# A vision tower on one core: the third stage's routing regrouped, and five program blocks made one

## The diff under test

- One block holds all five stages. Each stage is now a function that returns one function for each engine, and an engine goes on to its next stage without a common end.
- `qs`, `ks`, `vs` have two buffers, with semaphores by parity. Loads of attention wait for the stores that they read (`stored_for`) and no longer for all. `cs` holds the contexts of all units, with one semaphore per unit, so no store of contexts holds up the next ones. The banks' zeroing is moved before the last copy of values.
- In attention's last unit TensorE turns contexts of the third stage and projects the first ones (`mix_opening`).
- The third stage is written out in steps s = 0 to 10, with norm, transpose and gate lagging one and two steps. Routing is done for two groups, of six and of five units: softmax over the group, one transpose to rows of expert and tile, VectorE's eight-largest instruction, a ninth by a minimum over the rest, marks, a transpose back, and places by products with triangular and block masks. Tiles of the first group are gathered in the last step and after it, those of the second at the end.
- The normalized tokens overwrite `x1b`; the first expert's `w1` is split in the third stage on ScalarE and VectorE (before: ScalarE and GpSimd).
- The experts' slots are halved at the group border, 324 and 252 columns (before: 288 twice), and both layers go over halves first, then over rows of weights. The last stage's weights `spt` use the buffers of `cN`, are first loaded in the experts' stage, and later ones after the sum rather than before it.
- `over_units` writes out four units ahead of the loop (before: two), and all eight of attention.

```diff
-    for i in range(2):
-        body(i, i, 1)
+    for i in range(4):
+        body(i, i % 2, i // 2 + 1)
...
+        def stored_for(sp, a, done, each):
+            last = min((a * AB + AB - 1) // UB, NU - 1) if isinstance(a, int) else NU - 1
+            sp.wait_ge(done[0], (last // 2 + 1) * each)
+            sp.wait_ge(done[1], (last + 1) // 2 * each)
...
-                        if q == 0:
-                            dve.wait_ge(s_cst[par], (uses - 1) * CST + 16 * (1 - par))
...
+                def softmax_shift(g):
+                    n = len(GROUPS[g]) * 2
+                    dve.wait_ge(s_g, GROUPS[g][-1] + 1)
+                    logits = g_ps.rearrange("p (t e) -> p t e", e=E)[:, 2 * GROUPS[g][0]:2 * GROUPS[g][0] + n, :]
+                    nc.vector.tensor_reduce(gm[:, 0:n], logits, AX, ALU.max).then_inc(s_gm, 1)
...
+                def choose(g):
...
+                    for c in range(3):
+                        nc.vector.max(tg[:, c, :], Rg[:, c, :]).then_inc(s_top, 1)
+                    dve.wait_ge(s_top, 3 * g + 3)
+                    eighth = tg[:, :, 7]
+                    nc.vector.tensor_tensor(ag, Rg, eighth.unsqueeze(2).to_broadcast([n, 3, N]), ALU.is_ge).then_inc(s_ge, 1)
...
+                    nc.vector.tensor_reduce(c8[0:n], ag, AX, ALU.add).then_inc(s_cnt8, 1)
+                    nc.vector.scalar_tensor_tensor(out=rg, in0=ag, scalar=1.0, in1=Rg, op0=ALU.subtract,
+                                                   op1=ALU.mult).then_inc(s_rest, 1)
...
+                    for k, op in enumerate((ALU.is_gt, ALU.is_equal)):
+                        nc.vector.tensor_tensor(marks[0:n, k], Rg, ninth[0:n].unsqueeze(2).to_broadcast([n, 3, N]),
+                                                op).then_inc(s_mark, 1)
...
+                for s in range(NU):
+                    measure(s)
+                    if s >= 1:
+                        shift(s - 1)
+                    if s == GU + 2:
+                        softmax_divide(0)
+                    centre(s)
+                    if s == GU + 3:
+                        number(0)
+                    if s == NU - 1:
+                        hot(1)
+                    stream(s)
+                    if s == GU + 1:
+                        softmax_shift(0)
+                    if s == GU + 2:
+                        choose(0)
+                    if s == GU + 3:
+                        hot(0)
+                shift(NU - 1)
+                hot(2)
+                low_w1_first(0)
+                low_w1_first(1)
+                softmax_shift(1)
+                hot(3)
+                softmax_divide(1)
+                hot(4)
+                choose(1)
+                hot(5)
+                number(1)
...
+                def count(g):
...
+                    nc.tensor.matmul(cnt_ps[g][:, 0:n], low_of, mT[:, 0, 0:n], start=True, stop=True)
+                    nc.tensor.matmul(cnt_ps[g][:, GC:GC + n], blk_of, mT[:, 0, 0:n], start=True, stop=False)
+                    nc.tensor.matmul(cnt_ps[g][:, GC:GC + n], low_of, mT[:, 1, 0:n], start=False, stop=True).then_inc(s_cnt, 1)
...
+                def gather(t):
+                    pe.wait_ge(s_Sm, t + 1)
...
+                for s in range(NU):
+                    if s + 1 < NU:
+                        project(pe, s + 1)
+                    if s == 0:
+                        turn_context(pe, 2)
+                    if s >= 2:
+                        gate(s - 2)
+                    if s == GU + 2:
+                        rows_of_probs(0)
+                    if s == GU + 3:
+                        turn_marks(0)
+                        count(0)
+                    if s == NU - 1:
+                        gather(0)
+                        gather(1)
+                    if s >= 1:
+                        turn_normed(s - 1)
+                    if s + 3 < NU:
+                        turn_context(pe, s + 3)
...
+        with nc.allow_non_contiguous_dma(reason="bias columns"), nc.Block() as block:
+            @block.sync
+            def _(sp):
+                embed_sync(sp)
+                attend_sync(sp)
+                mix_sync(sp)
+                expert_sync(sp)
+                combine_sync(sp)
```

More of the change, by code:

```diff
@@ L37 @@
 TS = 3 * CAP
+NT = 2 * NU
+GU = (NU + 1) // 2
+GROUPS = (range(0, GU), range(GU, NU))
+HS = (2 * GU * TS, SLOTS - 2 * GU * TS)
 LN_EPS = 1e-5
@@ L72, in over_units @@
 def over_units(eng, body, units=NU):
-    for i in range(2):
-        body(i, i, 1)
[L78 to L82, removed]
+    for i in range(4):
+        body(i, i % 2, i // 2 + 1)
+    pairs = (units - 6) // 2 if units > AU else 0
+    if pairs:
+        with eng.Fori(0, pairs) as p:
+            body(p * 2 + 4, 0, p + 3)
+            body(p * 2 + 5, 1, p + 3)
+    for i in range(2 * pairs + 4, units):
         body(i, i % 2, i // 2 + 1)
@@ L171, in build @@
         stage = ExitStack()
-        qs = sb(stage, "qs", [P, KD, UT])
-        ks = sb(stage, "ks", [P, KD, UT])
-        vs = sb(stage, "vs", [TT, 2, D])
+        qs = [sb(stage, f"qs{k}", [P, KD, UT]) for k in range(2)]
+        ks = [sb(stage, f"ks{k}", [P, KD, UT]) for k in range(2)]
+        vs = [sb(stage, f"vs{k}", [TT, 2, D]) for k in range(2)]
+        pad = sb(stage, "pad", [T - B * N, D])
         qst = [sb(stage, f"qst{k}", [P, HEADS, N]) for k in range(2)]
@@ L187, in build @@
         s_T, s_Tc, s_PV, s_rc, s_ctx = sem("probs_turned"), sem("probsT_copied"), sem("PV_done"), sem("rec_done"), sem("ctx_done")
[L188 removed]
+        s_cst = [sem(f"ctx_stored{k}") for k in range(AU)]
         def load_qk(sp, i, par):
@@ L272, in build @@
             h_ps, x1T_ps, q_ps, k_ps, v_ps = bank[4], bank[5], bank[6], bank[7], bank[5]
[L274 to L287, removed]
-                        for h in range(KD):
[L289 to L361, removed]
-                            pe.wait_ge(s_wp, 6 * KD)
-                        pe.wait_ge(s_x1Tl, j + 1)
-                        for u in range(2):
@@ L544, in build, with body @@
-        with ExitStack() as ctx:
+                        last.then_inc(s_qk, 1)
+                def body(i, par, uses):
+                    lag = not (isinstance(i, int) and i == 0)
+                    pe.wait_ge(s_pTl, (i + 1) * 3)
+                    pe.wait_ge(s_h, i)
+                    for u in range(2):
+                        for k in range(KF):
+                            for a, b in PARTS:
+                                last = nc.tensor.matmul(h_ps[0:TT, u * D:(u + 1) * D], pT[a][:, k, u * TT:(u + 1) * TT],
+                                                        wT[b][:, k, :], start=(k == 0 and (a, b) == PARTS[0]),
+                                                        stop=(k == KF - 1 and (a, b) == PARTS[-1]))
+                    last.then_inc(s_hP, 1)
+                    if lag:
+                        turn_normed(i - 1)
+                    if not last_unit(i):
+                        patches(i + 1, 1 - par, uses + par)
+                    if lag:
+                        project(i - 1)
@@ new lines, in turn_context, with project @@
+            def turn_context(pe, i):
+                pe.wait_ge(s_c_in[i % 2], (i // 2 + 1) * 16)
+                pe.wait_ge(s_cTc, i)
+                for h in range(KD):
+                    for u in range(2):
+                        last = nc.tensor.transpose(cT_ps[:, h * UT + u * TT:h * UT + (u + 1) * TT],
+                                                   cN[i % 2][:, u, h * P:(h + 1) * P], ident[0:TT, 0:TT])
+                last.then_inc(s_cT, 1)
+            def project(pe, i):
+                pe.wait_ge(s_cTc, i + 1)
+                if i >= 2:
+                    pe.wait_ge(s_n1, (i - 1) * 2)
+                for u in range(2):
+                    for k in range(KD):
+                        nc.tensor.matmul(o_ps[i % 2][0:TT, u * D:(u + 1) * D], cT[i % 2][:, k, u * TT:(u + 1) * TT],
+                                         wo_s[:, k, :], start=(k == 0), stop=False)
+                    nc.tensor.matmul(o_ps[i % 2][0:TT, u * D:(u + 1) * D], ident[0:TT, 0:TT], x1b[:, 2 * i + u, :],
+                                     start=False, stop=True).then_inc(s_o, 1)
@@ new lines, in opening, with halves, sync @@
+            def opening(pe, q):
+                if q == 1:
+                    pe.wait_ge(s_sub, AU * AQ - 1)
+                    turn_context(pe, 0)
+                elif q == 2:
+                    project(pe, 0)
+                elif q == 3:
+                    turn_context(pe, 1)
+            def halves(ap):
+                return ap.rearrange("p (u e) -> p u e", u=2)
+            def sync(sp):
+                for i in range(NU - 2):
+                    sp.wait_ge(s_cT, i + 1)
+                    load_contexts(sp, i + 2)
+                    if i == 0:
+                        store_contexts(sp, attend_contexts, AU - 1)
+                    if i == 2:
```

(90 more changed lines are left out.)

1747 lines of the change are left out of this document (879 added, 868 removed).

## What the kernel has to compute

```python
h = einsum('bnf,df->bnd', patches(x), W) + b                       # 64 x 36 x 256
def attn(x):                                                       # x = layernorm(h)
    Q, K, V = (x @ w + b).reshape(B * 16, S, 16) ...
    ctx = softmax(Q K^T / 4) V ; out = ctx.reshape(B, S, 256) @ wo + bo + x
    return (out - mean) * rsqrt(var + 1e-5) * gamma + beta
h = h + attn(layernorm(h))
def ffn(x):                                                        # x = layernorm(h)
    probs = softmax(x @ gate_w)                                    # 8 experts
    top_p, top_idx = top_k(transpose(probs, (0, 2, 1)), 9)         # per image and expert
    y = (gelu(take(x, top_idx) @ w1[e]) @ w2[e]) * top_p[..., None]   # 256 -> 1024 -> 256
    return zeros.at[b, top_idx].add(y)
h = h + ffn(layernorm(h))
```

## The kernel as it stood

| | us |
|---|---|
| time, median of 3 (lowest, highest) | 640.09 (639.12, 640.8) |
| the profiled execution's own time | 634.33 |
| its span in the profile | 631.6 |
| TensorE (PE) busy | 540.3 (86%) |
| VectorE (DVE) busy | 445.8 (71%) |
| ScalarE (ACT) busy | 252.0 (40%) |
| GpSimd (POOL) busy | 252.0 (40%) |
| mean granted TensorE clock | 0.932 |

### One profiled run, no edit

How to read it: one execution, slowest core, us unless ns; L and a number is a source line. 1 busy time by engine, 2 the same in 40 slices (tenths; PEclk the granted TensorE clock), 3 DMA queues, 4 the chain that set the end, 5 groups by cost and what they waited for, 6 DMA issues and landing times. The chain is left out here.

```text
span 631.6 us, 13144 instructions
## 1 busy us (share of the span) xinstructions
PE 540.3 (86%) x4392; PEld 472.8 (75%) x4392; DVE 445.8 (71%) x1070; ACT 252.0 (40%) x560; POOL 252.0 (40%) x235
## 2 busy tenths in 40 slices
PE   3499989984799895788888667999999999999897
PEld 2499989874365464566666547999999999999885
DVE  2778878763587574378899656876968869688343
ACT  2224344430477562124433425362533625435132
POOL 2033323344698770133443353444635446354000
PEclk9789999997799897789999757999999999999999
DMA  5508586879657766711110002404224032220044
GB/s 171 160 15 119 126 121 120 119 91 120 111 72 96 94 89 84 180 35 39 42 36 24 26 12 79 133 3 134 66 66 132 3 130 66 66 66 1 25 127 129
DMA packets 138847, 52.60 MB, mean 83 GB/s; under 512 B 111544, under 2 KB 133308, under 8 KB 138812
## 3 DMA queue, kind: packets, MB, share of 16 engines
q1 hardware_dynamic: 136304, 50.10, 38.6%
q10 hardware_dynamic: 2508, 2.05, 1.1%
HBM read 37.99 MB, written 14.14 MB: 83 GB/s over the span
## 5 line engine op out<-in xcount | busy, mean ns | idle before, releaser
L1259 POOL TENSOR_TENSOR w_lo<-w2s,w_hi 128x256 fp32r<-128x256 f32 x64 | 55.0, 860 | 101.4 <-ACT w_hi L1243 101.4
L1290 DVE TENSOR_TENSOR hidden_lo<-hidden,hidden_hi 128x288 fp32r<-128x288 f32 x128 | 83.8, 659 | 0.0
L1217 PE MATMUL bank<-xin_hi,w_hi 128*128 128x288 f32 x256 | 77.1, 301 | 3.7 <-DVE xin_lo L1277 3.7
L1230 PE MATMUL bank<-hidden_hi,w_hi 128*128 128x288 f32 x256 | 76.8, 300 | 2.8 <-POOL w_lo L1259 1.9
L1217 PE MATMUL bank<-xin_hi,w_lo 128*128 128x288 f32 x256 | 76.7, 299 | 0.0
L1217 PE MATMUL bank<-xin_lo,w_hi 128*128 128x288 f32 x256 | 76.6, 299 | 0.0
L1230 PE MATMUL bank<-hidden_hi,w_lo 128*128 128x288 f32 x256 | 75.4, 295 | 0.0
L1230 PE MATMUL bank<-hidden_lo,w_hi 128*128 128x288 f32 x256 | 75.4, 294 | 0.0
L223 POOL TENSOR_TENSOR Kbd<-mk,Kc 128x1152 f32<-128x1152 f32 x32 | 67.8, 2151 | 18.1 <-ACT Kc L663 15.8
L1249 ACT ACTIVATE hidden<-bank 128x288 f32<-128x288 f32 x128 | 52.8, 412 | 38.7 <-PE bank L1217 29.0
L1287 DVE CAST hidden_hi<-hidden 128x288 fp32r<-128x288 f32 x128 | 55.6, 434 | 14.1 <-ACT hidden L1249 13.3
(11 more groups left out here) (138 smaller groups left out, 1347.7 us busy)
## 6 DMA issues: line engine op xcount, KB each, us to landing
w1s<-in_L_ffn_w SPq DMA_DIRECT2D x8, 1024.0 KB, 5.0
w2s<-in_L_ffn_w SPq DMA_DIRECT2D x8, 1024.0 KB, 5.5
xraw<-in_x SPq DMA_DIRECT2D x30, 216.0 KB
v_scratch<-vs SPq DMA_DIRECT2D x11, 216.0 KB
q_scratch<-qs SPq DMA_DIRECT2D x22, 108.0 KB, 4.5
k_scratch<-ks SPq DMA_DIRECT2D x22, 108.0 KB, 6.5
cN<-c_scratch SPq DMA_DIRECT2D x11, 216.0 KB
qst<-q_scratch SPq DMA_DIRECT2D x8, 288.0 KB, 4.4
```

The costliest lines, as they stand in the source:

```text
L1217: last = nc.tensor.matmul(bank[j][:, 0:HS], w1p[a][:, k, m * P:(m + 1) * P], xp[b][:, k, n * HS:(n + 1) * HS], start=(k == 0 and (a, b) == ...
L1230: last = nc.tensor.matmul(bank[4 + 2 * f + n][:, 0:HS], w2p[a][:, m, f * P:(f + 1) * P], hp[b][:, m, n * HS:(n + 1) * HS], start=(m == 0 a ...
L1259: nc.gpsimd.tensor_tensor(w2p[1][:, m], w2s[:, m], w2p[0][:, m], ALU.subtract).then_inc(s_w2l, 1)
L1290: nc.vector.tensor_tensor(part_of(1, i - 1), hf[(i - 1) % 4][:], part_of(0, i - 1), ALU.subtract).then_inc(s_hl, 1)
```

## Expected

TensorE was taken to bound the first and fourth stages, so gains come from borders and third stage: 7 + 5 + 11 + 3 + 26 + 1 = 53, less 11 given back, minus 42: 598 us, range 583 to 617.

## On the chip

Change in run time: -10.1%.

The kernel after takes 573.93 us in the median of four runs (573.66 to 574.72), the one before 639.61; the ratio is 0.8993, 95% interval 0.8933 to 0.9053.

The account below looks back on a forecast made before the run.

Parts of the forecast that it names:

- the third stage gave 20 us more than it was credited with: Third stage, first statistics to the experts' first product: 97 against 123 us, minus 26, before 11 us given back.
- VectorE is busy 71 of 83 us, so its removed work is the gain.: Third stage: VectorE busy 71.17 of 83 us; small operations, some 8 us a group, replace five per tile of three images.
- Eleven steps of 5.3 us, 8 us for the first group and a tail of 31.: Third stage after the change: steps 58 us, first group's chain 8, second group's chain and ten gathered tiles 31; 97 us.
- Thinner steps lower TensorE's clock, give back 11 us.: Thinner steps leave TensorE idle more often, with 0.50 granted after thin stretches; 11 us given back from the gains.
- The first border: Before attention's first scores: TensorE idle 7.96 us; one block, second q, k, v buffers and waits by parity remove about 7.
- Attention and the second border: First scores to third stage's first statistics: context space, turns and projection inside attention's end, other store waits; 5, 11 and 3 us.
- The store wait of 4.86 us: Second border: VectorE waits for an old context store; context space for all units was to take off 5 us.
- the late start of the next stage: Second border: third stage's first statistics start some 13 us later; turns and a projection inside attention's end take off 11 us.
- the 3 us for other waits: Attention and second border: 3 us taken off for other store waits.
- Experts and last stage: Experts' unequal halves have the same sum of columns; with the combination, minus 1 us.

## Review

### Why the prediction was wrong: the third stage gave 20 us more than it was credited with

The prediction had 42 us off and 598 us. Measured: 639.61 to 573.93 us, ratio 0.8993 (0.8933 to 0.9053).

**Main cause of the outcome.** The third stage, from its first statistics to the experts' first product, fell from 123.1 to 87.7 us, 35.4 of the 59.7 us between the two profiled spans. It fell because two things were done together. The old order was a loop through three engines: with all of VectorE's rank work left out of the old kernel the stage still took 115.4 us, its steps at full clock 8.7 to 9.3 us with VectorE idle for a third of them. With the product that spreads the probabilities left out as well, TensorE's work in a step fell from 7.8 to 6.8 us, and at the same clock the step stayed at 8.76 us. The new order without the smaller VectorE work is hardly better: with the old amount put back the stage took 120.1 us and the kernel 603.88 us. So:

| third stage, us | old VectorE work | rank work out, or the grouped one |
|---|---|---|
| old order | 123.1 | 115.4 |
| new order | 120.1 | 87.7 |

Either alone is worth 3 to 8 us, both 35.4. The lagged order takes the loop away (norm, transpose and gate run on data of earlier steps, and no tile is gathered before the last step), and then VectorE is what is left, at 4.26 us a step.

"New order" holds a third thing, which no run took by itself: TensorE's products in a step went from 44 to 28. In full steps of the old kernel TensorE was busy 7.9 us, and in the new ones it needs 4.07, with no idle time shown. So lag and less VectorE work alone could not have brought the step under some 7 to 8 us (an estimate from those busy times); moving the gathering out of the steps and dropping the spread product were needed too, and VectorE's 4.26 us is the limit by a narrow margin. One part of the order was measured by itself: with the shift back in its own step the stage took 9.2 us more, and VectorE waited 11.1 us for GpSimd's power.

**"VectorE is busy 71 of 83 us, so its removed work is the gain."** The direction came out, the reasoning did not. In the old kernel a full step took 8.8 to 9.5 us, VectorE was busy 8.5 of them, and a loop through ScalarE and TensorE was nearly as long (8.7 to 9.3 us with the rank work gone); a high busy share shows only the first. Half of the removed work taken out alone gave 0.9944 of the time, and VectorE's two waits for GpSimd and ScalarE grew from 4.6 to 14.8 us. The Trainium skill, page Perfetto Trace Analysis, section Identifying the Most-Contended Engine, says to go by occupancy and that the engine with the highest should be optimized first. This case's runs show its limit: VectorE, the busiest engine of the steps (80.92 us, TensorE 75.26), relieved of 20 us (down to 60.65), shortened them by 3.5 us (93.4 to 89.9).

By the trace the loop closes because ScalarE takes its work in the order written: the gate's small exponent (210 ns) stood behind the copy of a context that TensorE turns late in the step. With the rank work left out, the exponent's input was ready at 310.33 us, ScalarE sat idle until the copy began at 311.28, and the exponent ran at 311.70. That this chain is the loop is read from the trace; no run moved the exponent ahead of the copy. The Trainium skill, page PSUM — Partial Sum Buffer, section Engine vs sequencer instructions, says that the queues of ScalarE, VectorE and GpSimd are strictly first in, first out; the trace agrees (the exponent waited with its input ready, and VectorE 1.23 us for it).

**"Eleven steps of 5.3 us, 8 us for the first group and a tail of 31."** The step was mis-sized. I had taken the 4.64 us of the old kernel's first step, which still had gaps in it (its second statistics began 3.27 us after the first, now 3.03), and added two thirds of a microsecond for waits that the lags hide; a full step is 4.26 us. Over eleven steps that is 11.4 us too much. The steps with the first group's chain were forecast at 66 us and took 60.9, only 5 less, because a wait that had no term cancelled part of it: in the second step TensorE waited 4.98 us for contexts to come back from memory and the step took 11.09 us, 6.8 more than a full one. That this wait hid more than half of the error is luck. The tail was forecast at 31 us and took 26.8 (87.7 less 60.9). Together 9 us.

**"Thinner steps lower TensorE's clock, give back 11 us."** This is the step that failed most clearly. The clock did fall, from 0.96 to 0.83 over the steps, and cost little, because VectorE set most of them: full steps of 4.26 us ran at 1.00, and with the old VectorE work put back one step at a granted clock of 0.56 took 7.69 us and the next, at 0.99, 7.70. A lower clock is a cost only where TensorE ends the wait. The trace has one clear place: after the wait for contexts TensorE's turn, projection and sum took 6.1 us at 0.51, where the same products take 3.1 in full steps at 1.00, and VectorE waited for them; about 3 us, an estimate from those rows. Some more may lie around the first group's products (VectorE waits 2.04 us for them at 292 us), which no run isolated. The unneeded 11 us and the 9 us above are the 20 that the third stage gave beyond its credit.

**The first border, minus 7 forecast, 9.5 measured.** The mechanism, a block's end behind late stores, was right, and is sharper than I had it. Most of TensorE's 7.96 us of idle time needs both a common end of the block and single buffers behind late stores: five blocks alone leave 1.27 us, single buffers alone none, both together 6.01 us, with ScalarE's last copy 9.38 us late. The other 1.9 us of that idle time were not isolated. Another 1.4 us are the first stage's earlier end (its last product ends at 147.0 for 148.4 us).

**Attention and the second border, minus 19 forecast, 10.1 measured.** The store wait of 4.86 us went, and so did the late start of the next stage; but both were counted in full, while the opening placed inside attention held up attention's own last products. With the opening moved behind attention, the last context came 5.2 us sooner and the first statistics 3.4 us later after it: no loss. So the placing did not close the border; the early loads and the room for all contexts are what is left, and neither was taken out by itself. Part of the wait for contexts only moved, into the second step of the third stage (above). And the 3 us for other waits did not come: GpSimd's key blocks waited 16.1 us in attention for ScalarE's ordered keys, after 15.8 us in the old kernel, and ScalarE waited 6.5 us for keys to arrive, after 4.9.

**Experts and last stage, minus 1 forecast, 4.7 measured.** The experts gained 6.5 us and the last stage lost 1.8. These are the windows of the experts' products, before:

```profile
382.27:595.60 213.33, 210.51 (x1536) 206.96 (x1536) 164.54 (x317) 87.43 (x219) 94.75 (x91) 0.99 0.21 69
```

and after:

```profile
327.30:534.00 206.70, 206.40 (x1537) 205.99 (x1536) 147.89 (x317) 88.97 (x223) 100.16 (x92) 1.00 0.23 75
```

From the starts of TensorE's products, experts two to seven took 26.2 us each before and 25.8 after, and the first one 29.9 and 26.6. Before, TensorE waited 1.9 us in seven times for GpSimd's low weights and 0.9 us for VectorE's hidden values, and its first products took 0.44 us at the lower clock, where they later took 0.29; after, 0.2 us of waits show in all. I had called this stage unchanged because its columns add up the same. What the first-half-first order, the earlier weight splits and the warmer start each gave was not tried; nor was the last stage's loss.

**Blocks.** With the five blocks put back and all else kept, the ratio was 0.9169 (0.911 to 0.9228), some 11 us slower with an uncertainty of 5. The trace has 7.2 us, 5.4 of them in the third stage; TensorE's wait at the first border was 1.27 us.

### What to carry to other kernels

Before pricing removed work by an engine's busy share, follow one product of the stage round all engines to its own next start: if that loop is as long as the engine's work, only breaking the loop and cutting the work together pays, and each alone will look nearly useless. Then ask what the next engine needs for a step, here TensorE with 4.07 us beside VectorE's 4.26. The same holds for waits at a border: ask which two conditions it needs, and don't add up their fixes. And charge TensorE's clock only to stretches that TensorE ends, such as those right behind a wait for memory.

### What was not expected of the hardware

VectorE's eight-largest instruction is cheap beside comparisons: on 96 rows of 36 values it took 181 ns in the mean (six in the kernel, 0.8 us in all), where one comparison of 108x288 took 444 ns and 44 of them were needed. And with the old VectorE work put back, TensorE ran at a mean granted clock of 0.75 over 88 us while VectorE had work for 82.2 of them, and its full steps took 7.69 to 7.70 us at granted clocks from 0.56 to 1.00: a clock that low, so long, cost those steps nothing.
